# A residual convolution in 128x64 tiles fed by fold DMAs, rewritten in 64x64 tiles and two phases

### What does this kernel compute?

```python
# x: (32, 64, 112, 112) float32; gn = GroupNorm over 32 groups of 2 channels
# layer 0: 3x3 convolution, 64 -> 64 channels, weights are the signs of w (+1/-1) times alpha
x = x + conv2d(gn(x), where(w >= 0, 1, -1) * alpha, padding=1)
# layer 1
h = einsum('oc,bchw->bohw', w_in, gn(x))            # 64 -> 256 channels
h = irfft2(rfft2(h in 8x8 patches) * fft_filt)      # per patch
h = depthwise_conv3x3(h, w_dw)
x1, x2 = split(h, 2)
x = x + einsum('oc,bchw->bohw', w_out, gelu(x1) * x2)  # 128 -> 64 channels
```

### Which lines change?

`S` now keeps the layout of `halves`: the partitions are the two images, and high and low halves are a free dimension. ScalarE, GpSimd and VectorE write straight into `S`; the fold DMAs and `halves` are gone. The ring has 7 strips in place of 5, and ahead of the main loop three pairs of PSUM banks are used in turn in place of two. The contraction is now over 64 partitions, so a matmul is a 64x64 tile over a quarter strip (2 rows, 224 columns), and high and low halves are separate matmuls that add into the same bank. A group of four consecutive matmuls goes to the four quadrants: image `r` gives the rows of the array, `c` the columns. In phase 0 image `r` fills bank `r`, in phase 1 the other one. The quarters with `c != r` end on the other image's partitions, so VectorE adds the result with three instructions: one over 128 partitions and two over 64. Within a phase all nine taps of the high halves come first, then those of the low halves; phase 0 of a strip waits for the low halves only in between. In the part ahead of the main loop phase 1 of a strip stands behind phase 0 of the next. All loads of the second pair, and the constants ahead of them, are issued at once.

```diff
--- before.py
+++ after.py
...
     STRIPS = H // ROWS
     NBLK = W // BW
-    HALF_ROWS = ROWS // 2
-    TILE = HALF_ROWS * W
+    TILE = ROWS // 2 * W
+    QUARTER_ROWS = ROWS // 4
+    QUARTER = QUARTER_ROWS * W
     PITCH = W + 2
 
-    RING_STRIPS = 5
+    RING_STRIPS = 7
     RING = RING_STRIPS * ROWS
     NF = P * (P // 2 + 1)
     IMGS = 2
@@ -135,8 +136,8 @@
     NORM_STEPS = {CONV_FROM - 2: (EARLY + 1,), CONV_FROM - 1: (EARLY + 2,), CONV_FROM: (EARLY + 3, EARLY + 4), CONV_FROM + 1: (EARLY + 5,)}
 
...
-    FIRST_X1 = 6
-    GROUPX1_AFTER = 9
+    FIRST_X1 = 5
+    GROUPX1_AFTER = 10
...
-        S = sb("S", [PARTS * C, IMGS, RING, PITCH], F16)
-
-        halves = sb("halves", [128, 2, PARTS, ROWS, PITCH], F16)
+        S = sb("S", [IMGS * C, PARTS, RING, PITCH], F16)
+
...
-        EARLY_BANKS = (SLOT[0], SLOT[1], SLOT[2], SLOT[1], SLOT[2])
+        EARLY_BANKS = tuple(SLOT[(STRIPS + j) % 3] for j in range(FILL[0]))
...
-        def folded(n, j):
-
-            at = n * STRIPS + j
-            if at < FIRST:
-                return dma_fold[0], FOLD
-            return dma_fold[at % 2], FOLD * (at // 2 + 1 - at % 2)
+        def half_of(n, j, part):
+
+            row = (n * STRIPS + j) % RING_STRIPS * ROWS
+            return S[:, part, row:row + ROWS, 1:1 + W]
...
-
-            def fold(n, j):
-
-                at = n * STRIPS + j
-                row = at % RING_STRIPS * ROWS
-
-                if at >= RING_STRIPS:
-                    sp.wait_ge(pe_conv, at - RING_STRIPS + 2)
-                for part, ready in enumerate(((act_shi, at + 1), low_half(n, j))):
-                    sp.wait_ge(*ready)
-                    for r in range(IMGS):
-                        sp.dma_start(S[part * C:(part + 1) * C, r, row:row + ROWS, :].rearrange("p a b -> p (a b)"),
-                                     halves[r * C:(r + 1) * C, j % 2, part].rearrange("p a b -> p (a b)")).then_inc(dma_fold[j % 2], 16)
...
             load_const(((c_pick, pick), (filt_sb, filt), (c_taps, taps), (wdw_sb, w_dw), (ext32, ext), (win_sb[0:C, :], w_in),
-                        (win_sb[C:128, :], w_in)))
-            load_x(1, 0)
-            load_const(((c_fwd[:], forward), (c_id[:], identity), (c_nodes[:], nodes), (wout_sb[:], w_out)))
-            load_x(1, 1)
-            fold_first()
-            load_x(1, 2)
-            for j in range(FIRST, STRIPS):
-                if j % 2 == 0 and 2 + j // 2 < len(CHUNKS):
-                    load_x(1, 2 + j // 2)
-                fold(0, j)
-            for j in range(FILL[0] + 1):
-                fold(1, j)
-            for j in range(FILL[0] + 1, EARLY):
-                fold(1, j)
+                        (win_sb[C:128, :], w_in), (c_fwd[:], forward), (c_id[:], identity), (c_nodes[:], nodes), (wout_sb[:], w_out)))
+            for chunk in range(len(CHUNKS)):
+                load_x(1, chunk)
...
             def strip16(n, j):
 
-                if n or j >= 2:
-                    act.wait_ge(*folded(n, j - 2))
-                nc.scalar.activation(halves[:, j % 2, 0, :, 1:1 + W], strip(n, j), ACT.Identity, bias=nbx[n][:],
+                at = n * STRIPS + j
+                if at >= RING_STRIPS:
+                    act.wait_ge(pe_conv, at - RING_STRIPS + 2)
+                nc.scalar.activation(half_of(n, j, 0), strip(n, j), ACT.Identity, bias=nbx[n][:],
                                      scale=rstdx[n][:]).then_inc(act_shi, 1)
...
             def convolved(n, j, bank):
 
                 dve.wait_ge(pe_conv, n * STRIPS + j + 1)
-                rows = strip(n, j).rearrange("p (h r) c -> p h (r c)", h=2)
-                nc.vector.scalar_tensor_tensor(out=rows, in0=PS[:, bank:bank + 2, 0:TILE], scalar=alpha_sb[:], in1=rows,
-                                               op0=ALU.mult, op1=ALU.add).then_inc(dve_conv, 1)
+                rows = strip(n, j).rearrange("p (b q r) c -> p b q (r c)", b=2, q=2)
+                nc.vector.scalar_tensor_tensor(out=rows[:, :, 0], in0=PS[:, bank:bank + 2, 0:QUARTER], scalar=alpha_sb[:],
+                                               in1=rows[:, :, 0], op0=ALU.mult, op1=ALU.add)
+                for r in range(IMGS):
+                    own, other = slice(r * C, (r + 1) * C), slice((1 - r) * C, (2 - r) * C)
+                    last = nc.vector.scalar_tensor_tensor(out=rows[own, :, 1], in0=PS[other, bank:bank + 2, QUARTER:2 * QUARTER],
+                                                          scalar=alpha_sb[own], in1=rows[own, :, 1], op0=ALU.mult, op1=ALU.add)
+                last.then_inc(dve_conv, 1)
...
@@ -890,21 +854,21 @@
             for j in range(STRIPS):
                 stats_x(0, j)
             channels_x(0)
+            dve.wait_ge(dma_conv, 16 * N_CONV)
+            nc.vector.tensor_scalar(cge, craw, 0.0, 2.0, ALU.is_ge, ALU.mult).then_inc(dve_cge, 1)
+            dve.wait_ge(dve_cge, 1)
+            nc.vector.tensor_scalar(csign[:].rearrange("p t o -> p (t o)"), cge, 1.0, None, ALU.subtract).then_inc(dve_prep, 1)
             groups_x(0)
             shift_x(0)
             for j in range(FIRST):
                 first32(j)
             for j in range(FIRST):
                 first_low(j)
-            dve.wait_ge(dma_conv, 16 * N_CONV)
-            nc.vector.tensor_scalar(cge, craw, 0.0, 2.0, ALU.is_ge, ALU.mult).then_inc(dve_cge, 1)
-            dve.wait_ge(dve_cge, 1)
-            nc.vector.tensor_scalar(csign[:].rearrange("p t o -> p (t o)"), cge, 1.0, None, ALU.subtract).then_inc(dve_prep, 1)
             weights()
             for j in range(FIRST_X1):
                 stats_x(1, j)
             for j in range(STRIPS):
-                convolved(0, j, (SLOT[0], SLOT[1])[j % 2])
+                convolved(0, j, SLOT[j % 3])
                 stats_1(0, j)
                 if FIRST_X1 + j < STRIPS:
                     stats_x(1, FIRST_X1 + j)
@@ -952,23 +916,40 @@
                 pe.wait_ge(dve_agg1, n + 1)
...
+            def half_convolution(n, j, bank, phase):
+
+                if phase:
+                    pe.wait_ge(pe_half, n * STRIPS + j + 1)
+                else:
+                    pe.wait_ge(act_shi, n * STRIPS + min(j + 1, STRIPS - 1) + 1)
+                for part in range(PARTS):
+                    if part and not phase:
+                        for fresh in ((0, 1) if j == 0 else (j + 1,) if j + 1 < STRIPS else ()):
+                            pe.wait_ge(*low_half(n, fresh))
+                    for k, (dy, dx) in enumerate(CENTRE_FIRST):
+                        tap = (dy + 1) * 3 + dx + 1
+                        for r in range(IMGS):
+                            own = slice(r * C, (r + 1) * C)
+                            side = r ^ phase
+                            for c in range(2):
+                                quarter = 2 * side + (c != r)
+                                first = j * ROWS + quarter * QUARTER_ROWS
+                                rows = [i for i in range(QUARTER_ROWS) if 0 <= first + i + dy < H]
+                                at = (n * H + first + rows[0] + dy) % RING
+                                cut = min(len(rows), RING - at)
+                                for i0, m, row in ((rows[0], cut, at), (rows[0] + cut, len(rows) - cut, 0)):
+                                    if m > 0:
+                                        col = (c != r) * QUARTER + i0 * W
+                                        last = nc.tensor.matmul(
+                                            PS[c * C:(c + 1) * C, bank + side, col:col + m * W], csign[own, tap, :],
+                                            S[own, part, row:row + m, 1 + dx:1 + dx + W], start=k == 0 and part == 0,
+                                            stop=k == 8 and part == 1, skip_group_check=True)
+                last.then_inc(pe_conv if phase else pe_half, 1)
+
             def convolution(n, j, bank):
 
-                for fresh in ((0, 1) if j == 0 else (j + 1,) if j + 1 < STRIPS else ()):
-                    pe.wait_ge(*folded(n, fresh))
-                for k, (dy, dx) in enumerate(CENTRE_FIRST):
-                    tap = (dy + 1) * 3 + dx + 1
-                    for h in range(2):
-                        first = j * ROWS + h * HALF_ROWS
-                        rows = [i for i in range(HALF_ROWS) if 0 <= first + i + dy < H]
-                        at = (n * H + first + rows[0] + dy) % RING
-                        cut = min(len(rows), RING - at)
-                        for i0, m, row in ((rows[0], cut, at), (rows[0] + cut, len(rows) - cut, 0)):
-                            for r in range(IMGS if m > 0 else 0):
-                                last = nc.tensor.matmul(
-                                    PS[r * C:(r + 1) * C, bank + h, i0 * W:(i0 + m) * W], csign[:, tap, :],
-                                    S[:, r, row:row + m, 1 + dx:1 + dx + W], start=k == 0, stop=k == 8, skip_group_check=True)
-                last.then_inc(pe_conv, 1)
+                half_convolution(n, j, bank, 0)
```

(68 more changed lines are left out.)

### Where does the old version spend its time?

The page is one execution under the profiler, slowest core; times in us unless marked ns, Lnnn a source line. Parts: engine busy times, 40 slices in busy tenths (PEclk is TensorE's granted clock), DMA queues, the critical chain, the costliest instruction groups (busy, mean ns, idle before and its releaser), DMA issues.

```text
span 656.8 us, 26477 instructions; the slowest of 8 cores (649.9 to 656.8 us)
## 1 busy us (share of the span) xinstructions
PE 596.1 (91%) x11784; PEld 364.3 (55%) x11784; DVE 573.6 (87%) x747; ACT 416.5 (63%) x576; POOL 464.4 (71%) x233
## 2 busy tenths in 40 slices
PE   0139899999999999999999899999999999999995
PEld 0015666656666655566566456566665666656552
DVE  4776776678999999997797999999999999999995
ACT  0135565357777777777564576777777777777763
POOL 0024454278888888997765788888898888888884
PEclk9998999999999999999999999999999999999999
DMA  8996854310000021122200000000000000000001
GB/s 268 290 243 170 199 124 103 73 30 4 27 31 31 31 100 75 58 60 59 59 31 2 31 31 31 34 27 31 31 26 8 31 31 31 31 31 32 31 31 60
DMA packets 17543, 43.17 MB, mean 66 GB/s; under 512 B 3254, under 2 KB 11288, under 8 KB 17432
## 3 DMA queue, kind: packets, MB, share of 16 engines
q1 hardware_dynamic: 17432, 41.50, 21.5%
HBM read 15.57 MB, written 12.85 MB: 43 GB/s over the span
## 4 chain that ended last, share of the span: by engine, by line
PE 73%; DVE 8%; DMA 7%; issue 4%; ACT 3%; POOL 2%; SPq 1%; POOLq 0%; DVEq 0%
PE PS L1014 24%; PE PS L1000 12%; PE PS L1031 12%; PE PS L968 9%; PE PS L1044 7%; PE PS L989 6%; DMA S<-halves 4%; DMA X<-in_x 3%; DVE v L784 3%; PE PS L979 2%; DVE hf L774 1%; POOL halves L494 1%; ACT halves L549 1%; POOL v_lo L500 1%; DVE bn L757 1%
## 5 line engine op out<-in xcount | busy, mean ns | idle before, releaser
L500 POOL TENSOR_TENSOR v_lo<-v,v_hi 128x1024 f16<-128x1024 f32 x196 | 414.2, 2142 | 100.8 <-ACT v_hi L584 100.5
L784 DVE TENSOR_TENSOR v<-PS,smul 128x1024 f32<-128x1024 f32 x196 | 231.4, 1216 | 2.5 <-PE PS L1014 2.2
L584 ACT ACTIVATE v_hi<-v 128x1024 f16<-128x1024 f32 x196 | 203.3, 1054 | 41.6 <-PE PS L1031 21.3
L1014 PE MATMUL PS<-hf,c_nodes 64*64 64x512 f32 (+1 forms) x1792 | 194.9, 549 | 1.2 <-DVE hf L774 0.7
L1031 PEld LDWEIGHTS PS<-c_ext,v_hi 64*128 64x128 f16 x3360 | 102.8, 94 | 33.4 <-DVE hf L774 19.4
L774 DVE TENSOR_TENSOR hf<-PS,mult 128x1024 f32<-128x1024 f32 (+1 forms) x112 | 118.4, 1080 | 0.0
L1031 PE MATMUL PS<-c_ext,v_hi 64*128 64x60 f16 (+2 forms) x3360 | 110.4, 185 | 6.8 <-ACT carry L608 2.5
L968 PE MATMUL PS<-S,csign 128*64 128x448 f16 (+2 forms) x1068 | 101.3, 349 | 15.6 <-DMA S<-halves 15.4
L1031 PE MATMUL PS<-c_ext,v_lo 64*128 64x60 f16 (+2 forms) x3360 | 109.8, 185 | 0.6 <-issue 0.6
L1000 PE MATMUL PS<-win_sb,xf 64*128 64x256 f32 x784 | 106.0, 395 | 0.8 <-DVE v L784 0.8
L1031 PEld LDWEIGHTS PS<-c_ext,v_lo 64*128 64x128 f16 x3360 | 98.0, 93 | 7.0 <-issue 0.7
(11 more groups left out here) (50 smaller groups left out, 399.9 us busy)
## 6 DMA issues: line engine op xcount, KB each, us to landing
S<-halves SPq DMA_DIRECT2D x104, 114.0 KB, 2.3
X<-in_x SPq DMA_DIRECT2D x12, 896.0 KB, 9.5
out_x<-X SPq DMA_DIRECT2D x23, 448.0 KB, 2.5
X<-in_x SPq DMA_DIRECT2D x4, 448.0 KB, 13.3
out_x<-X SPq DMA_DIRECT2D x3, 392.0 KB, 2.4
out_x<-X SPq DMA_DIRECT2D x2, 504.0 KB, 3.2
S<-halves SPq DMA_DIRECT2D x4, 228.0 KB, 4.2
hf<-in_x SPq DMA_DIRECT2D x1, 896.0 KB, 8.3
```

The costliest lines, as they stand in the source:

```text
L500: nc.gpsimd.tensor_tensor(v_of(v_lo, at), v32_of(b, s, at), v_of(v_hi, at), ALU.subtract).then_inc(pool_vlo, 1)
L584: nc.scalar.activation(v_of(v_hi, at), v32_of(b, s, at), ACT.Copy).then_inc(act_vhi, 1)
L784: nc.vector.tensor_tensor(v32[:, v_buf(b, s, at)], PS[:, bank:bank + 2, :].rearrange("p i (k c) -> p i k c", c=C2), smul[:].unsqueeze(1).u ...
L1014: last = nc.tensor.matmul(PS[img * 64:(img + 1) * 64, bank + patch, col:col + (k1 - k0) * C2], c_nodes[own, which * 64:(which + 1) * 64], ...
```

### What were the times without the change?

| | before |
|---|---|
| median of 3 runs | 658.05 us |
| profiled execution, span of the slowest core | 656.8 us |
| spans of the 8 cores | 649.9 to 656.8 us |
| TensorE matmul busy | 596.1 us (91%) |
| VectorE busy | 573.6 us (87%) |
| ScalarE busy | 416.5 us (63%) |
| GpSimd busy | 464.4 us (71%) |
| convolution matmuls (line 968) | 1068 recorded, 101.3 us busy, 349 ns mean of one |
| fold DMAs | 104 of 114 KB, median 2.3 us from issue to landing, and 4 of 228 KB |

### What happened to the run time?

New time over old: 1.0651, so slower.

The changed kernel takes 701.56 us (median of 4 runs, 701.39 to 715.02) against 658.78 us (median of 4 runs of the kernel before): a ratio of 1.0651, 95% interval 1.0609 to 1.0692. The prediction was 647 us. The profiled execution has a span of 699.4 us on its slowest core. In every run of one kernel of the experiments (E5) at least four cores stood at a clock of about 0.953 and took some 20 us longer than the others, so it has no ratio and is read from its undisturbed cores.

The account below looks back on a forecast made before the run. Ahead of the loop the convolution starves for folds, then TensorE binds; after the change VectorE limits there, TensorE in the loop. 658 - 13 (earlier loop start) + 2 (longer adds in the loop) = 647 us, range 636 to 664.

Parts of the forecast that it names:

- The folds starve the convolution: Ahead of the main loop: TensorE waits 15.4 us for folds; starting some 6 us earlier, 12 to 13 us gained.
- A strip costs TensorE 3.5 to 3.7 us: Convolution: 144 half-column matmuls, four at once, some 24 ns each; issue every 14 ns allows it, no loss.
- The add costs 3 x 0.6 us: VectorE's add per strip in three instructions; 4.1 us a strip with both statistics, about 3.0 without the loads'.
- all fourteen strips at VectorE's pace: Ahead of the loop: 9 x 4.1 + 5 x 3.0 us from about 43 us, first pair ends at 95 us.
- In the main loop the longer add counts 2 us: Main loop: nine strips cost VectorE 0.65 us more each, 6 us, of which 2 count.
- The way to the other side: Convolution: incomplete overlap or instruction stalls, 33 ns a matmul, 28 strips add 33 us: 678 us; slower by over 1%: 0.17.

Follow-up runs that it names:

- E5: Changed kernel with strips whole in steps 10 to 12, add as one instruction, 72 matmuls of 448 columns per strip: 675.61 us; undisturbed cores 649.0 to 653.2 us.

### Why was the prediction wrong?

The main cause is the add of a strip. It went from one VectorE instruction of 1.15 us to three of together 2.07 us, and the convolution is a hand-over between TensorE and VectorE in which VectorE was nearly as loaded as TensorE (3.45 against 3.6 us a strip). The kernel before with nothing but that longer add takes 674.5 us, a ratio of 1.0232 (about 15 of the 43 us); the changed kernel with the add in one instruction takes 679.3 us instead of 701.6. Second are stops of TensorE: with half as many matmuls for the same columns the changed kernel takes 692.2 us, 9.4 us less, and where add and order (the third cause) are already put back, halving them takes another 15.6 to 18.5 us off (medians and slowest of the cores at a clock of 0.99). Third is the order of the phases in steps 10 to 12, the steps of the main loop with two strips of the convolution each: with each strip whole the changed kernel takes 689.0 us. With add and order put back it takes 673.6 us, and with all three edits (the halved matmuls leave the low halves out of the sum) the cores at a clock of 0.992 to 0.995 take 649.0 to 653.2 us, where the cores of the kernel before take 649.9 to 656.8 us. So the three together hold the whole loss. They are not a plain sum: ahead of the main loop the long add holds VectorE at 4.22 us a strip and the stops hold TensorE at about 4.2, so that either edit alone wins 3.0 or 3.7 us there and all together 19.1.

Point by point:

- *The folds starve the convolution, it can start 6 us earlier, and the stretch ahead of the main loop gets 12 to 13 us shorter.* The start was right. It starts at 33.2 instead of 39.8 us, and the first add stands at 42.75 us (forecast: about 43). The gain of 12 to 13 us that the forecast drew from it was too large. With add, order and matmul count put right, ScalarE's first copy of `xT`, which opens the main loop, starts at 99.9 to 102.4 us on the four cores at a clock of 0.992 to 0.995 (median 100.8) where the eight cores of the kernel before have 101.5 to 109.2 (median 105.8): the early start and the missing folds are worth about 5 us, 7.7 between the slowest cores, as read from the traces; the removal of the folds wasn't run alone.
- *A strip costs TensorE 3.5 to 3.7 us, because a matmul with its weight load can start every 14 ns.* The streamed part was right: 128 matmuls take 3.20 us, 25 ns each, so four 64x64 tiles do run at once. The step that failed is the issue: the 14 ns came from bursts of 40 matmuls that last half a microsecond. Over longer stretches TensorE stops after 128 matmuls and 128 weight loads, 256 instructions, or after a multiple of that; from 63.21 to 66.63 us 128 matmuls take 3.42 us, so a strip of 144 takes 3.85 us, and with the add in one instruction, where VectorE waits for TensorE at every strip, the strips come 4.2 us apart. The profile's page fits blocks of that size: 5953 instructions more, and 24 packets more of 16 KB in the instruction queue (93 to 117), which is 248 instructions a packet. Page "Runtime: NRT & Kernel Launch" of the Trainium skill, section on instruction fetch, says that instructions come in blocks of 16 KiB, 256 of them, and that crossing a boundary is mostly hidden. The trace agrees on the block; on the cost the measurement decides: 0.19 to 0.30 us from 63 to 81 us and up to 0.90 us later ahead of the main loop, all without a load running, and 3.25 and 2.54 us right behind or beside loads that keep the DMA engines 0.98 busy. That the stops are waits for instructions was read from this; the loads were not moved to test it. That the short matmuls bring those of the convolution was shown: with 72 of 448 columns they are gone.
- *The add costs 3 x 0.6 us.* Mis-sized: it is 0.68 + 0.69 + 0.69 us. VectorE's 4.1 us a strip became 4.22 us, close enough. The failure is what was made of it: the forecast took all fourteen strips at VectorE's pace and put the end of the first pair at 95 us. It came at about 112 us, for three things that the sum didn't hold. The stops of TensorE during the loads held VectorE up: its second add waited 3.09 us for TensorE and started at 50.16 us, 7.4 us behind the first. The statistics of the second pair stand in TensorE's order behind phase 0 of strip 10, and in VectorE's behind the adds of strip 9, so TensorE stood still for 6.3 us. And ScalarE could normalise the second pair only after that, at 99.75 us, so strips waited for it again.
- *In the main loop the longer add counts 2 us.* This is the step that failed most dearly: undoing the long add alone wins about 20 us in the main loop of the changed kernel, and putting it alone into the kernel before costs about 11 us there. The two steps around the fills of the pipeline lost 6.8 us and steps 10 to 12 19.5 us. The forecast took VectorE's added time for time that mostly goes by unseen; but VectorE's two adds stand in one piece behind the strips, as they did before, and TensorE's next work needs both. The changed order lets the first strip end later, so VectorE first idles 5.56 us (3.56 us with the strips whole) and then has the same work ahead of it, and TensorE runs at half clock behind the waits. With the strips whole these three steps take 82.0 us instead of 95.0, with the add whole 84.0, with both 78.0 (before: 75.5).
- *The late loads were left out.* The three steps of the main loop beside them lost 5.6 us. One stop of TensorE of 2.54 us, in matmuls of layer 1 while the DMA engines are 0.98 busy, and the half clock behind it make one step 22.97 us long instead of 17.4. With half the matmuls in the convolution it takes 17.78 us; what makes the stop fall there is open.
- *The clock was left out.* After the standstills of 3.25 and 6.30 us ahead of the loop, the stop of 2.54 us in it and the waits in steps 10 to 12, TensorE runs at half clock for some microseconds (0.50 to 0.58 in the rows of 4 us). From the mean granted clock, 0.967 over 699.4 us against 0.997 over 656.8 us, about 21 us of full rate are missing. That is an upper bound on what the clock cost, as TensorE wasn't wanted all the while. It is a follower of the waits and not a cause beside them: with add and order put back the clock is 0.989 to 0.994, and no run held the clock while keeping the waits.
- *The way to the other side.* The forecast named the doubled rate of instructions, 33 ns a matmul and 678 us. The stops did come, but the price with them is 27 to 29 ns. Halving the matmuls alone returns 9.4 us: it was not the first cause, though worth 15.6 to 18.5 us once add and order are put back. The stronger one, two engines at nearly equal pace of which the slower just got 0.9 us more, stood in the forecast as a term of 2 us.

### What carries over to other kernels?

When two engines hand strips to each other at nearly the same pace, a change that spares a third resource but lengthens one engine's part by 0.9 us a strip is paid in full, and more, at each place where the other one waits; count the cost of the add first. Where both engines have become slower, undoing one alone shows little: here 3.0 and 3.7 us ahead of the main loop, and 19.1 us with all three edits. Let the first of two strips end as early as it can: interleaving them makes the consumer idle longer and leaves it the same work afterwards. Read an issue rate over more than 256 instructions, and ask what a wait of a few microseconds does to TensorE's clock afterwards.

### What did the runs show of the hardware?

- With matmuls of 25 ns, each with its weight load, TensorE stops again and again after 256 instructions: for 0.19 to 0.30 us from 63 to 81 us in the changed kernel, for 0.26 to 0.86 us with the add in one instruction, and for 1.13 and 3.25 us beside and right behind a bulk load (DMA engines 0.98 busy). Behind standstills of 3.25 and 6.30 us it ran 510 and 432 matmuls without a stop in the timeline. At 50 ns a matmul (448 columns in 64x64 tiles) no stop stands in the convolution, even with the DMA engines at 0.96 to 0.99. The matmuls of layer 1 can be hit too: 2.54 us in the changed kernel beside a load.
- VectorE's `scalar_tensor_tensor` from PSUM over 64 partitions and 448 elements takes 0.69 us, the same as over 128 partitions, and two of 448 elements take 1.38 us where one of 896 takes 1.15.
- Four 64x64 tiles with float16 operands of 224 columns give 25 ns a matmul between the stops (128 in 3.20 us), so 144 of them stream in 3.6 us, the same as 36 matmuls of 448 columns in two 128x64 tiles (3.62 us with the tail).
